# Experts' results scattered to their tokens inside the expert stages, and combined by direct transfers

### What is the reference?

```python
def _L2_ffn_ref(hidden_states, Wr, br, Wgu, bgu, Wd, bd):
    logits = jnp.einsum('bsh,he->bse', hidden_states, Wr) + br
    topk_vals, topk_idx = jax.lax.top_k(logits, TOP_K)
    router_scores = jax.nn.softmax(topk_vals, axis=-1)
    ...
    sel = jnp.take_along_axis(down, topk_idx[..., None], axis=2)
    output = jnp.sum(sel * router_scores[..., None], axis=2)

def _L3_ffn_ref(x, Wg, W1, b1, W2, b2):
    probs = jax.nn.softmax(jnp.einsum('btc,ce->bte', x, Wg), axis=-1)
    top_vals, top_idx = jax.lax.top_k(probs, TOP_K)
    ...
    out = jnp.einsum('bte,btec->btc', gates, y)
...
    x = _L0_conv_ref(x, ...)
    x = _L1_conv_ref(x, ...)
    t = _to_tokens(x)
    t = t + _L2_attn_ref(_ln_t(t), ...)
    t = t + _L2_ffn_ref(_ln_t(t), ...)
    t = t + _L3_attn_ref(_ln_t(t), ...)
    t = t + _L3_ffn_ref(_ln_t(t), ...)
```

### What was edited?

`dispatch` appends to each row a 193rd word, the place of its result: token times 2 plus the choice. The expert stage loads these targets beside the rows (`load_rows`, a transfer of 256 words of 4 bytes for each tile, issued by SyncE once the buffer's previous store is through) and stores its results with two indirect scatters for each tile instead of one direct store. Rows that belong to no token carry a target behind the 16,384 used ones; those are written by `spare_targets`, one transfer of 18,432 words of 4 bytes at a stride of 772 bytes, at the start behind the zero rows and again behind the first mixture layer. `combine` then reads the results in the order of the tokens, by 32 direct transfers of SyncE, four deep. In `dispatch` ScalarE normalises each tile twice, into one copy for each choice, and VectorE copies the ids in.

```diff
@@ -21,6 +21,8 @@
 EPS = 1e-5
 E = 8
 ETOK = 2 * P
+ROW = C + 1
+NOWHERE = 2 * TOK
 ETILES = 2 * TOK // ETOK + E
 
...
@@ -235,9 +238,11 @@
                 if not from_probabilities:
                     sp.dma_start(br[:, :], w["br"].partition_broadcast(P)).then_inc(router_in, 16)
                 sp.dma_start(tri, consts["moe"][0]).then_inc(tables_in, 16)
-                for place, source in zip((rev, floor, index), consts["moe"][1:]):
+                for place, source in zip((rev, floor, index), consts["moe"][1:4]):
                     sp.dma_start(place, source.partition_broadcast(P)).then_inc(tables_in, 16)
-                sp.wait_ge(consts["zeroed"], 16)
+                sp.wait_ge(consts["zeroed"], 48 if from_probabilities and consts["phases"] > 1 else 32)
+                sp.dma_start(plan["ids"][:, :, :], consts["moe"][4]).then_inc(ids_in, 16)
+                sp.wait_ge(ids_in, 16)
                 for place, source in norm["weights"]:
                     sp.dma_start(place, source).then_inc(norm["weights_in"], 16)
 
...
     with ExitStack() as ctx:
         m = Mem(nc, ctx, tag + "_dispatch")
-        xn = m.sb("xn", [P, RING, C])
+        xn = m.sb("xn", [P, RING, 2, ROW])
         at = m.sb("at", [P, RING, 2], U32)
         xn_ready = m.sem("xn_ready")
         at_ready = m.sem("at_ready")
@@ -418,9 +424,11 @@
                         act.wait_ge(written[k], r * 32)
                         hold(act, act_held)
                     at_tile = bass.ds(r * RING + k, 1)
-                    nc.scalar.activation(xn[:, k, :], x_res[:, at_tile, :].rearrange("p a c -> p (a c)"),
-                                         ACT.Identity, bias=norm["shift"][:, at_tile],
-                                         scale=norm["rstd"][:, at_tile]).then_inc(xn_ready, 1)
+                    for c in range(2):
+                        ins = nc.scalar.activation(xn[:, k, c, 0:C], x_res[:, at_tile, :].rearrange("p a c -> p (a c)"),
+                                                   ACT.Identity, bias=norm["shift"][:, at_tile],
+                                                   scale=norm["rstd"][:, at_tile])
+                    ins.then_inc(xn_ready, 1)
 
                 ring_rounds(act, RING, tile)
 
@@ -430,6 +438,8 @@
                     if not first_round(r):
 
                         dve.wait_ge(written[k], r * 32)
+                    nc.vector.tensor_copy(xn[:, k, :, C:ROW].bitcast(U32), plan["ids"][:, bass.ds(r * RING + k, 1), :]
+                                          .rearrange("p a c -> p c a"))
                     nc.vector.tensor_copy(at[:, k, :], plan["rows"][:, :, bass.ds(r * RING + k, 1)]
                                           .rearrange("p c a -> p (c a)")).then_inc(at_ready, 1)
 
@@ -443,7 +453,7 @@
                     hold(pool, pool_held)
                     for c in range(2):
                         pool.indirect_dma_start(rows_dram, bass.IndirectOffsetOnAxis(ap=at[:, k, c:c + 1], axis=0),
-                                                xn[:, k, :], None).then_inc(written[k], 16)
+                                                xn[:, k, c, :], None).then_inc(written[k], 16)
 
                 ring_rounds(pool, RING, tile)
                 for k in range(RING):
...
@@ -451,75 +461,53 @@
         m.clear()
 
-def combine(nc, x_res, plan, rows_dram, tag, out=None):
+def combine(nc, x_res, plan, by_token, tag, out=None):
+
+    RING, PART = 4, 2
+    PARTS = TILES // PART
     with ExitStack() as ctx:
         m = Mem(nc, ctx, tag + "_combine")
+        y = m.sb("y", [P, RING, PART, 2, C])
+        loaded = [m.sem(f"loaded{k}") for k in range(RING)]
         half = m.sem("half")
+        added = m.sem("added")
         stored = m.sem("stored")
         with nc.Block() as block:
+            @block.sync
+            def _(sp):
+                results = by_token[0:2 * TOK, :].rearrange("(t p c) f -> p t c f", p=P, c=2)
+
+                def load(k):
+                    sp.dma_start(y[:, k % RING, :, :, :], results[:, k * PART:(k + 1) * PART, :, :]
+                                 ).then_inc(loaded[k % RING], 16)
+
+                for k in range(RING):
+                    load(k)
+                for k in range(PARTS):
+                    sp.wait_ge(added, (k + 1) * PART)
+                    if k + RING < PARTS:
+                        load(k + RING)
+                    if out is not None and k % 4 == 3:
+                        done = slice((k - 3) * PART, (k + 1) * PART)
+                        sp.dma_start(out[:, done, :], x_res[:, done, :]).then_inc(stored, 16)
+                if out is not None:
+                    sp.wait_ge(stored, PARTS // 4 * 16)
 
             @block.vector
             def _(dve):
+                def add_up(k, t, c):
+                    n = k * PART + t
+                    return nc.vector.scalar_tensor_tensor(out=x_res[:, n, :], in0=y[:, k % RING, t, c, :],
+                                                          scalar=plan["gates"][:, c, n:n + 1], in1=x_res[:, n, :],
+                                                          op0=ALU.mult, op1=ALU.add)
+
+                for k in range(PARTS):
+                    dve.wait_ge(loaded[k % RING], (k // RING + 1) * 16)
+                    for t in range(PART):
+                        add_up(k, t, 0).then_inc(half, 1)
+                    dve.wait_ge(half, (k + 1) * PART)
+                    for t in range(PART):
+                        add_up(k, t, 1).then_inc(added, 1)
         m.clear()
 
@@ -527,7 +515,7 @@
 
     norm = {"rstd": m.sb("rstd", [P, TILES])[:, :], "shift": m.sb("shift", [P, TILES])[:, :]}
     plan = {"gates": m.sb("gates", [P, 2, TILES]), "rows": m.sb("rows", [P, 2, TILES], U32),
-            "expert": m.sb("expert", [P, ETILES], I32)}
+            "expert": m.sb("expert", [P, ETILES], I32), "ids": m.sb("ids", [P, TILES, 2], U32)}
     return norm, plan
 
@@ -541,22 +529,44 @@
     return rows.rearrange("(j t p) c -> p (j t) c", p=P, t=2)[:, bass.ds((r * 2 + u) * 2, 2), :]
 
-def load_rows(sp, rows_in, xg, xg_in, tp_ready):
+def load_rows(sp, held, rows_in, xg, xg_in, tp_ready, to, to_in, ys_out):
+
+    last = ETILES // 2 - 1
+
+    def rows(r, u):
+        sp.dma_start(xg[:, u, :, :], rows_of(rows_in, r, u)[:, :, 0:C]).then_inc(xg_in[u], 16)
+
+    def targets(r, u):
+        sp.dma_start(to[:, u, :].unsqueeze(2), rows_of(rows_in, r, u)[:, :, C:ROW].bitcast(U32),
+                     allow_slow_non_contiguous=True
+                     ).then_inc(to_in[u], 16)
 
     for u in range(2):
-        sp.dma_start(xg[:, u, :, :], rows_of(rows_in, 0, u)).then_inc(xg_in[u], 16)
-    with sp.Fori(1, ETILES // 2) as r:
+        rows(0, u)
+    for u in range(2):
+        targets(0, u)
+    for u in range(2):
+        sp.wait_ge(tp_ready, u + 1)
+        rows(1, u)
+    with sp.Fori(2, last + 1) as r:
         for u in range(2):
-
             sp.wait_ge(tp_ready, r * 2 + u - 1)
-            sp.dma_start(xg[:, u, :, :], rows_of(rows_in, r, u)).then_inc(xg_in[u], 16)
-
-
-def store_rows(pool, held, rows_out, ys, ys_out, ys_ready, r, u):
+            rows(r, u)
+            sp.wait_ge(ys_out[u], (r - 1) * 32)
+            targets(r - 1, u)
+    for u in range(2):
+        sp.wait_ge(ys_out[u], last * 32)
+        targets(last, u)
+
+
+def store_rows(pool, held, by_token, ys, ys_out, ys_ready, to, to_in, r, u):
 
     pool.wait_ge(ys_ready, r * 2 + u + 1)
+    pool.wait_ge(to_in[u], r * 16 + 16)
     hold(pool, held)
-    pool.dma_start(rows_of(rows_out, r, u), ys[:, u, :, :]).then_inc(ys_out[u], 16)
+    for t in range(2):
+        pool.indirect_dma_start(by_token, bass.IndirectOffsetOnAxis(ap=to[:, u, t:t + 1], axis=0),
+                                ys[:, u, t, :], None).then_inc(ys_out[u], 16)
 
 def turn_rows(nc, tp, rows, ident):
...
@@ -999,7 +1015,7 @@
                     e = owner_of(dve, plan, j)
                     if not first_round(r):
 
-                        dve.wait_ge(ys_out[u], r * 16)
+                        dve.wait_ge(ys_out[u], r * 32)
                     dve.wait_ge(y_ready, j + 1)
                     nc.vector.tensor_tensor(ys[:, u, :, :], y_ps[u][:, 0:2 * C].rearrange("p (t c) -> p t c", t=2),
                                             bd[:, bass.ds(e, 1), :].broadcast_to([P, 2, C]),
@@ -1016,6 +1032,10 @@
                 finish(LAST, 1)
         pctx.close()
         combine(nc, x_res, plan, rows_out, "l2f")
+        with nc.Block() as block:
+            @block.sync
+            def _(sp):
+                consts["spare_targets"](sp)
         m.clear()
 
@@ -2783,6 +2803,8 @@
     lay["moe_tri"] = (row_of < row_of.T).astype(np.float32)
     lay["moe_rev"] = np.arange(E, 0, -1).astype(np.float32)
     lay["moe_floor"] = (np.arange(TOK // ETOK) * ETOK).astype(np.float32)
+    lay["moe_ids"] = (np.arange(TOK).reshape(TILES, P).T[:, :, None] * 2 + np.arange(2)).astype(np.uint32)
```

(49 more changed lines are left out.)

### Where does the old version spend its time?

How to read it: one execution, slowest core, us unless ns; L and a number is a source line. 1 busy time by engine, 2 the same in 40 slices (tenths; PEclk the granted TensorE clock), 3 DMA queues, 4 the chain that set the end, 5 groups by cost and what they waited for, 6 DMA issues and landing times. The chain is left out here.

```text
span 6928.0 us, 139785 instructions
## 1 busy us (share of the span) xinstructions
PE 4892.4 (71%) x46024; PEld 3814.4 (55%) x46025; DVE 4586.2 (66%) x10128; ACT 2648.7 (38%) x8929; POOL 1447.6 (21%) x1237
## 2 busy tenths in 40 slices
PE   6777777967777777777777777751794397169990
PEld 2333335756656666666666566551583376169990
DVE  5777773249999999999999999952464444212223
ACT  3334332225555455554554555532220132223330
POOL 2332331110000000000000000005325300554447
PEclk8777778977676777667776676655897697589995
DMA  4000000011111111111111111111222102111113
GB/s 139 7 5 7 7 0 6 0 38 69 69 65 68 69 69 69 69 69 67 69 72 63 69 69 69 69 39 53 72 76 72 41 0 60 51 53 46 45 42 109
DMA packets 139932, 369.61 MB, mean 53 GB/s; under 512 B 29410, under 2 KB 94667, under 8 KB 113716
## 3 DMA queue, kind: packets, MB, share of 16 engines
q1 hardware_dynamic: 105556, 283.58, 11.8%
q0 software_dynamic: 33792, 78.69, 3.6%
HBM read 286.69 MB, written 75.50 MB: 52 GB/s over the span
## 5 line engine op out<-in xcount | busy, mean ns | idle before, releaser
L2660 PE MATMUL l2a_g<-l2a_feat,l2a_onehot 128*128 128x33 bf16 x27648 | 780.9, 183 | 403.7 <-ACT l2a_values L2263 202.1
L2660 PEld LDWEIGHTS l2a_g<-l2a_feat,l2a_onehot 128*128 128x128 bf16 x27648 | 765.3, 100 | 473.6 <-issue 237.3
L2526 DVE TENSOR_REDUCE l2a_dots<-l2a_prod 128x144 f32<-128x2304 f32 x192 | 489.6, 2550 | 4.5
L2609 PE MATMUL l2a_s<-l2a_qkT 32*128 32x128 f32 (+1 forms) x1536 | 486.1, 452 | 0.0
L1892 PE MATMUL l_y<-l_hc,l_selT 128*96 128x512 f32 x384 | 300.2, 876 | 262.2 <-POOL l_hc L1730 261.7
L2632 PE MATMUL l2a_m<-main_ident,l2a_pv 128*96 128x128 f32 x2304 | 335.2, 317 | 152.2 <-DVEq L2467 152.2
L2632 PEld LDWEIGHTS l2a_m<-main_ident,l2a_pv 128*96 128x96 f32 x2304 | 327.2, 199 | 172.3 <-issue 168.8
L1730 POOL TENSOR_TENSOR l_hc<-l_hs,l_bc 128x512 f32<-128x512 f32 x192 | 243.4, 1268 | 717.3 <-DVE l_hs L1797 716.1
L2534 DVE TENSOR_SCALAR l2a_onehot<-l2a_spread,l2a_pos 128x4096 bf16<-128x4096 bf16 x288 | 360.7, 1281 | 43.8 <-DVE l2a_hd L2428 20.1
L2609 PEld LDWEIGHTS l2a_s<-l2a_qkT 32*128 32x128 f32 x1536 | 310.6, 250 | 85.6 <-issue 37.9
L700 PE MATMUL l3f_expert_h<-l3f_tT,l3f_w_own 96*128 96x256 f32 x2592 | 333.6, 287 | 8.9 <-POOL l3f_w_own L657 6.7
(11 more groups left out here) (412 smaller groups left out, 11365.5 us busy)
## 6 DMA issues: line engine op xcount, KB each, us to landing
l2a_spread<-l2a_idx_rows SPq DMA_DIRECT2D x192, 1024.0 KB
rows_in<-main_zeros SPq DMA_DIRECT2D x1, 13824.0 KB, 59.6
l2f_xg<-rows_in SPq DMA_DIRECT2D x72, 192.0 KB, 2.4
rows_out<-l2f_ys POOLq DMA_DIRECT2D x72, 192.0 KB, 2.4
l3f_xg<-rows_in SPq DMA_DIRECT2D x72, 192.0 KB, 2.4
rows_out<-l3f_ys POOLq DMA_DIRECT2D x72, 192.0 KB, 2.4
l3f_w<-in_l3f_w SPq DMA_DIRECT2D x2, 4608.0 KB, 32.8
l_xT<-in_l_xT SPq DMA_DIRECT2D x16, 384.0 KB, 3.7
```

What stands on the lines that cost most here:

```text
L2526: nc.vector.tensor_reduce(dots[:, quad_of(s[2]), 0:NPROD], prod[:, :, :, :], AX.X, ALU.add).then_inc(S["dots_ready"], 1)
L2609: ins = nc.tensor.matmul(o, qkT[rows, u, j, t * P:(t + 1) * P], qkT[rows, u, 4 + j // 2, 0:nk], start=False, stop=j % 2 == 1, skip_group_c ...
L2660: ins = nc.tensor.matmul(o[:, a * FEAT:a * FEAT + 2 * HS + 1], onehot[:, kt, at:at + P], feat3[:, s[1], kt, part, h, 0:2 * HS + 1], start= ...
```

### How fast was the old version?

| what | us |
|---|---|
| median of 3 runs | 6927.68 (6922.16 to 6930.2) |
| the profiled execution's own time, and its span | 6929.71, 6928.0 |
| first combine, first to last indirect issue | 5286.6 to 5445.5 |
| second combine, first to last indirect issue | 6757.6 to 6916.9 |
| first expert stage, first to last store | 4916.1 to 5281.4 |
| second expert stage, first to last store | 6144.9 to 6752.5 |
| load of the third chunk in the first layer: issued, then to landing | 20.7, 58.9 |
| SyncE's issues of the chunks' loads, third to last of 16 | 20.7 to 843.4 |
| memory attention: last weight load issued, first product that needs them | 5455.7, 5458.7 |
| memory attention: VectorE's statistics end, and normalising of the first tile starts | 5473.1, 5476.4 |

### What happened to the run time?

Faster: a run takes 2.8% less time than it did.

The changed kernel takes 6730.72 us (median of 4, 6724.65 to 6735.11), the kernel before 6928.8 us beside it: ratio 0.9718, 95% interval 0.9706 to 0.973. It is 198 us faster. The profiled execution took 6724.65 us with a span of 6722.8 us.

A forecast was written before the change was run, and what follows sets the result against it. It took GpSimd's indirect issues to bound the combines before, VectorE after, and TensorE the expert stages. Its sum was 6928 - 200 + 4 + 65 + 20 = 6817 us; it predicted 6815 us, range 6750 to 6905.

The forecast's parts named there:

- each combine loses about 100 us, 200 in all: Both combining stages: with direct transfers VectorE's additions set the pace at some 60 us, so each stage loses about 100 us.
- the scatters cost 4 us in the expert stages: Both expert stages: the added indirect issues fit into GpSimd's idle time, so 4 us for both, with the last stores.
- the price of the small writes: Writing 18,432 spare targets of 4 bytes: 50 to 80 ns per packet, a pass 58 to 92 us, say 75.
- Second pass, +65 us forecast: Before the memory attention: its loads queue behind the pass and the attention stage waits, +65 us, since statistics cover some 8.
- First pass, +20 us forecast: At the program's start: the pass holds up the third chunk's load, needed at about 135 us, +20 us.

### Why was the prediction wrong: direct combining gave a little more, the small writes cost under half of what was taken?

The prediction was 6815 us with a range from 6750 to 6905 us; measured were 6730.72 us.

**Main cause of the gain.** Combining is no longer paced by GpSimd's indirect issues. Before the change 128 gathers of each combine started 1.25 us apart; now 32 direct transfers of SyncE feed VectorE, and its additions set the pace. With the direct combine put alone into the kernel before, without scatters or targets (it then adds up rows of other tokens, with the same work and bytes), the time fell from 6922 to 6702 us, 220 us, which is more than the whole gain of 198. In the trace the two combines went from 158.2 to 46.5 us and from 158.6 to 54.5 us.

**The step "each combine loses about 100 us, 200 in all"** had the right mechanism and was 16 to 20 us short. It took VectorE's additions back to back at 0.418 us with gaps, 60 us. In the first new combine they start 0.36 us apart (46.0 us for 127 steps) although each lasts 0.413 us. Where no wait lies between two of them, the next starts after 0.33 us, so neighbours overlap; across the one wait in the middle of each group of four it is 0.45 us. The old loop had 0.56 us between the two additions of a tile, the second of which waits for the first. The second combine shares the DMA engines with the stores of the result and waits 7 us for loads after its first; it takes 54.5 us.

**The step "the scatters cost 4 us in the expert stages"** held, as far as the runs can tell. With both passes of spare targets moved off the path the kernel took 6706.7 us, 4.7 us more than with direct combining alone, which the intervals of the two ratios (0.9668 to 0.97 and 0.9658 to 0.9692) don't separate. By the traces of these two it is 5 us from the first dispatch to the first combine (561.9 against 557.0) and 3 in the second layer (815.1 against 812.5); against the kernel before (559.3 and 814.1) it is 4 in all. GpSimd's busy time rose by some 90 us in each stage, but the stages kept their 366 and 610 us, because TensorE sets their pace: it is busy 364.2 and 609.1 us of them. GpSimd waited 0.3 us for the loads of the targets in the first stage.

**The step that failed: the price of the small writes.** The forecast took 50 to 80 ns for a packet, from the zero rows' 52 ns for 768 bytes, thus 75 us for a pass of 18,432 words of 4 bytes. Measured from issue to landing, a pass takes 27.3 to 32.8 us, 24 to 28 ns a packet. With two more passes put ahead of the attention, the three landed 28.8 and 28.7 us behind one another, 25 ns a packet.

The 52 ns were a misreading as well. They came from the 59.6 us between issue and landing, and in the first 17.5 of these the queue was still moving x. The issues in the kernel before (start us, us, engine, line), and the two stretches (window, its length, busy PE, PEld, DVE, ACT, POOL, granted clock, DMA share, GB/s):

```profile
18.33 0.34 SPq L2814 DMA_DIRECT2D main_x_res<-in_x  x1
18.72 0.43 SPq L2817 DMA_DIRECT2D rows_in<-main_zeros  x1
```

```profile
18.70:36.20 17.50, 13.02 (x15) 2.67 (x13) 2.79 (x4) 6.46 (x10) 0.00 (x0) 1.00 0.95 373
36.20:78.30 42.10, 24.19 (x39) 8.81 (x39) 22.55 (x36) 14.41 (x19) 10.03 (x8) 0.94 1.06 338
```

The load of x lands at 36.2 and the zero rows at 78.3. The second stretch moves 14.2 MB, which is the zero rows' 13,824 KB: they took 42.1 us, 37 ns a row. At 338 GB/s, near the 373 of the stretch before, they look bound by their bytes, though no run varies these alone; so they were no price for a packet of 4 bytes, and an addition on top for small writes was not borne out. The Trainium skill says in "DMA: Bandwidth & Descriptors", section "Specifications", that a transfer below 512 bytes makes the engine read, modify and write. Whatever of that happens here, the words of 4 bytes took 0.65 to 0.78 of the time of as many rows of 768.

- *Second pass, +65 us forecast:* the mechanism held, the size didn't. In the trace of the changed kernel the product that needs the weights started 31.1 us behind the last addition, where it was 9.8 before. Of these 21.3 us VectorE's statistics, which run at the same time, covered 8, as forecast, and the attention's first normalising came 13.3 us later (40.8 against 27.5 us); in the trace of the second measurement it was 18.7. With only that pass issued behind the attention's loads, the product started 10.6 us behind the last addition. The time was 6725.9 us (kernel before 6922.2 us beside it), 20 us less than the 6746.4 us of the changed kernel in its second measurement (kernel before 6923.0 us), and no less by the ratio than in its first. The Trainium skill has this order in "DMA: Bandwidth & Descriptors", section "Queues, rings and completion order": on each engine descriptors are taken in the order of the ring. The trace agrees: the pass lands at 5369.6, and the last of the nine loads issued behind it at 5372.2; with the pass behind them it was 5355.4.
- *First pass, +20 us forecast:* near what was measured, by luck: three errors cancelled. The pass was cheaper (24 to 29 us from the zero rows' landing to its own, not 75). The zero rows, which the forecast left at 59.6 us, landed 23 to 28 us later by their new stride of 772 bytes. And the third chunk is needed at 115 us, not at 135: that is where TensorE's wait for it began in all five traces that have one (in the kernel before, where the chunk lay ready, its first product started at 119.6). The load landed at 127 us in the first trace and at 135 to 137 in four others, where the forecast had 155; TensorE waited 12.4 and 19.8 to 21.5 us. What the wait costs is less sure. Moving this pass as well took the time from 6725.9 to 6706.7 us, but by the traces the first dispatch of the changed kernel started only 5 us (first measurement) and 15 us (second) later than with both passes moved (4733.1, 4742.9 and 4728.1).

**What was open in between.** All but direct combining added 49 us to the kernel before, direct combining took 220 off, and yet the changed kernel had been 198 us faster. Measured a second time it took 6746.4 us, 177 us less than the kernel before beside it, and the sum was 171. So little or nothing is saved twice; the two measurements differ by 16 us, in part by how late the third chunk comes and by how long the second pass takes. Part of the spread is the clock. In the changed kernel's trace four products of the fourth chunk took 1.92 us, and 3.65 us in the trace before, about half the rate (start, us, engine, line; third and fourth chunk):

```profile
127.31 3.64 PE L1899 MATMUL l_g<-l_xT,l_down 96*48 96x512 f32 x4 [12.37 <-DMA l_xT<-in_l_xT]
...
195.33 1.92 PE L1899 MATMUL l_g<-l_xT,l_down 96*48 96x512 f32 x4
```

```profile
119.61 3.65 PE L1879 MATMUL l_g<-l_xT,l_down 96*48 96x512 f32 x4
...
189.80 3.65 PE L1879 MATMUL l_g<-l_xT,l_down 96*48 96x512 f32 x4
```

The first of these two traces is of the changed kernel, the second of the kernel before. The third chunk came 7.7 us later in the changed kernel, the fourth 5.5 and the fifth 2.7 us later (260.3 against 257.6): the level at 2.4 GHz, reached a chunk earlier, made up part of the wait. But the wait is not shown to be what raised it: with direct combining alone, where nothing waits, the fourth chunk also took 1.92 us.

By stages, the trace of the changed kernel against that of the kernel before gives: the two combines -215.8 us, the stretch behind the first combine +13.3, from each dispatch to the first addition of its combine +3.9 for both, up to the first dispatch +1.7, the attention and second routing -6.9, the end -1.4, together -205.2 us (span 6722.8 against 6928.0). All but the combines add up to +11 us here, and to +33 in the trace of the second measurement. The sizes of the small parts were also measured in two ways, by different runs: taking them out one after the other gave 20 us for the second pass, 19 for the first and 5 for the rest, 44 in all, and adding them all to the kernel before cost 49.

### What carries over to other kernels?

Indirect transfers were paid here at GpSimd's issue, 1.25 us for 128 rows, so put them into a stage that another engine bounds and leave direct transfers for the stage that has nothing else to do. Before you make a price from a time between issue and landing, take off what was ahead in the same queue, 17.5 of 59.6 us here, and do not take a large packet as the floor for a small one: a pass of small writes took under half of the 75 us that the rows suggested. And put bulk writes that nobody needs soon behind the next stage's loads in the same queue: moving the two passes took 40 us off the 6746.

### What did the hardware show that was not expected?

- 18,432 writes of 4 bytes at a stride of 772 bytes, from one issue of SyncE, land in 27.3 to 32.8 us, 24 to 28 ns for each packet of an engine. Passes behind one another land 28.7 and 28.8 us apart, and each issue behind such a pass holds SyncE for 20 to 29 us.
- The same 18,432 rows of 768 bytes take 42.1 us at a stride of 768 and 66.6 us at a stride of 772 bytes, counted from the landing of the transfer ahead of them (59.6 and 84.3 us from their issue). The second with no pass behind them, in the kernel with both passes moved:

```profile
37.50:104.10 66.60, 42.57 (x75) 17.55 (x75) 40.74 (x62) 20.83 (x28) 15.07 (x12) 0.85 1.14 214
```

- VectorE's additions of 128x192 fp32 start 0.33 us apart where each lasts 0.413 us and no wait lies between them, and 0.45 to 0.56 us apart across a wait.
- With the scatters in the first expert stage a VectorE operation on 96x512 elements took 917 to 966 ns on average in four traces, and 423 ns in the two without them.
